# Slots of a mixture of experts interleaved in groups of four pages, and a later prefilling of them in runs of twelve rows

### What is the reference?

```python
x = x + _L0_conv_ref(_ln_c(x), Wq, bq, Wk, bk, Wv, bv, gamma)   # attention along rows and columns
t = _to_tokens(x)                                               # (8, 2304, 256)
t = t + _L0_ffn_ref(_ln_t(t), expert_sel, keys, values)

# _L0_ffn_ref, for tokens xt (T, 256), E = 32, H = 64, TOP_K = 2
sel = sigmoid(xt @ expert_sel.T)
sel_val, sel_idx = top_k(sel, TOP_K)
w = zeros((T, E)).at[arange(T)[:, None], sel_idx].add(sel_val)
h = relu(einsum('td,edh->teh', xt, keys))
out = einsum('teh,te,ehv->tv', h, w, values)
```

### Which lines change?

Within each group of four pages (PG) the rows are interleaved: row r of page g lies at 4r + g of the group, so that a page load reads four rows (4160 bytes) in one run for each partition. The slot number that the gate works out is turned into that order by integer operations on VectorE: five operations take the place of one copy, with three more waits between them. The prefilling writes twelve rows in one run for each partition, with the tail numbers in the matching order; `slots_dram` is rounded up to whole transfers. ScalarE issues it once the weights and the first two images have landed, instead of once the constants are set.

```diff
-    slots_d = nc.dram_tensor("slots_dram", (NPAGE * PAGE, ROW), F32, kind="Internal").ap()
+    slots_d = nc.dram_tensor("slots_dram", (-(-NPAGE // UN) * UN * PAGE, ROW), F32, kind="Internal").ap()
...
-            iota(x2t[:, 0:UN, C], [[PAGE, UN]], base=NA, channel_multiplier=1, **small).then_inc(tails_set, 1)
+            iota(x2t[:, 0:UN, C], [[1, UN]], base=NA, channel_multiplier=UN, **small).then_inc(tails_set, 1)
...
             act.wait_ge(tails_set, 2)
+            act.wait_ge(w_loaded, NW)
+            for p in range(2):
+                act.wait_ge(x_loaded[p], 16)
             for g in range(0, NPAGE, UN):
-                n = min(UN, NPAGE - g)
-                act.dma_start(slots_d[g * PAGE:(g + n) * PAGE, :].rearrange("(g p) n -> p g n", p=P),
-                              x2t[:, 0:n, :]).then_inc(prefilled, 16)
-            act.wait_ge(w_loaded, NW)
+                act.dma_start(slots_d[g * PAGE:(g + UN) * PAGE, :].rearrange("(p g) n -> p (g n)", p=P),
+                              x2t[:, 0:UN, :].rearrange("p g n -> p (g n)")).then_inc(prefilled, 16)
...
+                whole, at_row, at_page, low = (sloti[:, j] for j in range(4))
+                g.then(nc.vector.tensor_copy(whole, slotf[:]))
+                ts(at_row, whole, PAGE - 1, LOG_PG, ALU.bitwise_and, ALU.logical_shift_left)
+                g.then(ts(at_page, whole, LOG_PAGE, PG - 1, ALU.logical_shift_right, ALU.bitwise_and))
+                tt(low, at_row, at_page, ALU.bitwise_or)
+                g.then(ts(whole, whole, LOG_PAGE + LOG_PG, LOG_PAGE + LOG_PG, ALU.logical_shift_right, ALU.logical_shift_left))
                 if not isinstance(i, int) or i > 0:
                     dve.wait_ge(row_sent, i * SENT)
-                nc.vector.tensor_copy(slot[:], slotf[:]).then_inc(slot_ready, 1)
+                tt(slot[:], whole, low, ALU.bitwise_or).then_inc(slot_ready, 1)
...
-                    sp.dma_start(pages_in[:, q % RING], d.rearrange("(g p) n -> p g n", p=P)).then_inc(pages_loaded[q % RING], 16)
+                    sp.dma_start(pages_in[:, q % RING], d.rearrange("(p g) n -> p g n", p=P)).then_inc(pages_loaded[q % RING], 16)
```

More of the change, by code:

```diff
@@ L44, in build @@
     UN = 12
+    PG = 4
+    LOG_PAGE, LOG_PG = 7, 2
     HALF = TPB // 2
@@ L130, in build @@
         slotf = sb("slotf", [P, TPB, TOPK])
+        sloti = sb("sloti", [P, 4, TPB, TOPK], U32)
         slot = sb("slot", [P, TPB, TOPK], U32)
@@ L229, in build @@
         VSTEPS = 3
-        GSTEPS = 29
+        GSTEPS = 32
         SENT = 16 * TPB * TOPK
@@ L970, in build @@
         phase.close()
-        PG = 4
         RING = UN // PG
```

### Where does the old version spend its time?

The page is one execution under the profiler, slowest core; times in us unless marked ns, Lnnn a source line. Parts: engine busy times, 40 slices in busy tenths (PEclk is TensorE's granted clock), DMA queues, the critical chain, the costliest instruction groups (busy, mean ns, idle before and its releaser), DMA issues. The chain is left out here.

```text
span 1717.4 us, 28595 instructions
## 1 busy us (share of the span) xinstructions
PE 1284.7 (75%) x9604; PEld 1103.4 (64%) x9605; DVE 874.9 (51%) x2544; ACT 678.9 (40%) x1619; POOL 660.1 (38%) x655
## 2 busy tenths in 40 slices
PE   3003996996996996996996996960299888888883
PEld 3002975974974975975975965850188777777772
DVE  4004087377278278278278377351344545555553
ACT  0004515515515515425425434410066555555551
POOL 4000010630720720620710711616177766666672
PEclk9556897996996996996996996975699999999996
DMA  9993001301301301301401300302666988999998
GB/s 321 340 337 118 29 1 57 112 30 58 122 20 58 129 14 58 122 27 53 134 24 44 132 4 15 122 7 87 160 195 203 322 297 305 315 341 333 317 314 316
DMA packets 136785, 257.34 MB, mean 150 GB/s; under 512 B 15440, under 2 KB 101808, under 8 KB 133552
## 3 DMA queue, kind: packets, MB, share of 16 engines
q1 hardware_dynamic: 59184, 114.04, 21.2%
q0 software_dynamic: 29184, 80.32, 12.5%
q10 hardware_dynamic: 48304, 61.48, 10.8%
HBM read 113.51 MB, written 142.12 MB: 149 GB/s over the span
## 5 line engine op out<-in xcount | busy, mean ns | idle before, releaser
L339 POOL DMA_INDIRECT slots_dram<-x2t,slot x288 | 284.4, 988 | 484.3 <-DVE slot L832 391.3
L1084 POOL DMA_INDIRECT y_dram<-ybuf,y_to x320 | 308.3, 963 | 176.2 <-DVE ybuf L1213 102.4
L1213 DVE SCALAR_TENSOR_TENSOR ybuf<-bank,weight,pages_in 128x256 f32<-128x256 f32 x320 | 152.7, 482 | 179.3 <-PE bank L1123 179.0
L1123 PE MATMUL bank<-vals_sb,hT 128*128 x640 | 204.9, 403 | 32.6 <-issue 14.9
L487 PE MATMUL bank<-QK 98*96 98x96 f32 x384 | 68.4, 335 | 192.9 <-DVE QK L896 176.2
L1114 PEld LDWEIGHTS bank<-xT,key 128*128 128x128 f32 x1280 | 199.0, 196 | 18.6 <-ACT xT L1150 0.7
L1114 PE MATMUL bank<-xT,key 128*128 128x128 f32 x1280 | 200.2, 280 | 0.3 <-ACT xT L1150 0.3
L487 PEld LDWEIGHTS bank<-QK 98*96 98x96 f32 x384 | 57.9, 239 | 219.9 <-issue 138.9
L561 PE MATMUL bank<-PT,XT 96*128 96x96 f32 x1536 | 182.5, 274 | 0.0
L561 PEld LDWEIGHTS bank<-PT,XT 96*128 96x128 f32 x1536 | 177.8, 192 | 0.0
L345 POOL TENSOR_TENSOR sv<-sv,mhalf 128x18 f32<-128x18 f32 x8 | 26.0, 3247 | 324.4 <-DVE sv L742 324.4
(11 more groups left out here) (165 smaller groups left out, 2157.4 us busy)
## 6 DMA issues: line engine op xcount, KB each, us to landing
pages_in<-slots_dram SPq DMA_DIRECT2D x80, 520.0 KB
slots_dram<-x2t ACTq DMA_DIRECT2D x26, 1560.0 KB, 15.9
y_in<-y_dram SPq DMA_DIRECT2D x48, 768.0 KB, 8.3
XB<-in_x SPq DMA_DIRECT2D x8, 2304.0 KB, 8.7
out_dram<-o_out ACTq DMA_DIRECT2D x48, 384.0 KB, 3.0
R<-rsum_row SPq DMA_DIRECT2D x8, 1152.0 KB, 6.5
y_dram<-ybuf,y_to POOLq DMA_INDIRECT x320
slots_dram<-x2t,slot POOLq DMA_INDIRECT x288
```

The source lines that it names most:

```text
L339: nc.gpsimd.indirect_dma_start(out=slots_d, out_offset=bass.IndirectOffsetOnAxis(ap=slot[:, t, k:k + 1], axis=0), in_=x2t[:, t, :], in_off ...
L1084: nc.gpsimd.indirect_dma_start(out=y_d, out_offset=bass.IndirectOffsetOnAxis(ap=y_to[:, u % UN:u % UN + 1], axis=0), in_=ybuf[:, u % UN, : ...
L1123: nc.tensor.matmul(bank[6 + u % 2][:, 0:C], hT[:, u % XR, :], vals_sb[:, bass.ds(e, 1), :], start=True, stop=True).then_inc(y_ready, 1)
L1213: stt(ybuf[:, u % UN, :], bank[6 + u % 2][:, 0:C], weight[:, r, u % PG:u % PG + 1], pages_in[:, r, u % PG, 0:C], ALU.mult, ALU.add).then_i ...
```

### What were the times without the change?

| | before |
|---|---|
| time, median of 3 runs | 1716.06 us (1715.91 to 1724.21) |
| profiled execution: its time, its span | 1719.16 us, 1717.4 us |
| PE busy | 1284.7 us (75%) |
| DVE busy | 874.9 us (51%) |
| ACT busy | 678.9 us (40%) |
| POOL busy | 660.1 us (38%) |
| prefilling | 26 transfers of 1560.0 KB and one of 1040.0 KB |
| page loads | 80 transfers of 520.0 KB |

### What happened to the run time?

The edit saved 1.7% of the run time.

The changed kernel takes 1692.41 us, median of 4 runs (1686.99 to 1695.9), against 1715.99 before (1714.29 to 1724.21): ratio 0.9832, 95% interval 0.9808 to 0.9857. The two medians differ by 23.6 us, which alone is a ratio of 0.9863; the ratio 0.9832 stands for 29 us. Either way the gain is under 2%, and the time lies outside the forecast range of 1608 to 1680.

The account below looks back on a forecast made before the run. The prediction took ScalarE's instruction stream, held while issuing the prefilling, as the bound where the change acts first. From 1716 us it took 55 for the start and 15 for the last stage's page loads: 1646 us, range 1608 to 1680.

Parts of the forecast that it names:

- the mechanism at the start: ScalarE's prefilling issue: held by back pressure from a queue with room counted in packets; 3,456 instead of 40,960 release it earlier.
- the faster packets: Prefilling: early loads in 9216-byte packets ran at 424 GB/s against 337, so 43 MB need 101 to 128 us.
- the hold, forecast at 50 us: ScalarE's prefilling issue: held for the first 48%, about 50 us, free near 80, 57 us earlier.
- 1,800 packets: ScalarE's DMA queue: some 1.9 MB or 1,800 packets still queued at the last issue's end, assumed to fit again.
- The start: Prefilling: starts when the second image, issued near 22 instead of 33 us, lands near 31.
- 10 us for the short transfers: First image: its short transfers for the maxima may cost 10 us more beside the prefilling.
- 15 us for the page loads in 4160-byte runs: Last stage: half of the page loads' DMA saving falls on the path, estimated and taken as 15 us.
- the saving of 25 us: Last stage: page loads, 126 us of all DMA engines at 337 GB/s, might take 20% less in 4160-byte runs.
- The terms of the start: Prefilling and first image: earlier release less dearer short transfers, net gain 47 to 84 us, likeliest 55.
- that of the last stage: Last stage: page loads in longer runs gain 15 us, as PE and its weight loads wait for pages.
- the case in which the whole prefilling fits in the queue: ScalarE's prefilling issue: if all packets fit, ScalarE is free near 43, 94 us earlier.
- The rival that would have made the kernel slower: ScalarE's queue holds bytes, not packets: release only at 153, kernel 1732 us; slower by over 0.5% had chance 0.05.

### Why was the prediction wrong?

**The main cause of the gain, and of its small size.** ScalarE's stream is held while it issues the prefilling, and everything behind it waits. With packets of 12,480 instead of 1,040 bytes that hold fell from 130.35 to 69.83 us, but it began 27 us later, at 34.02, since the issue now waits for the weights and two images. Released at 103.88 instead of 137.44, the kernel gained 33.6 us less 4.9 us of longer waits for the short transfers that take the maxima of the scores to memory and back, 28.7 us in all; that stood at 27.4 us at the start of the second phase, and 23.2 us at the end of the span. That the hold and not the traffic is what costs was shown outright: with only eight of the 27 transfers issued ahead of the arithmetic and the rest spread over the first image, the same 43 MB and the same packets, ScalarE was let go at 42.60 us and the ratio to the kernel before was 0.953 instead of 0.9832, about 50 us.

**Right: the mechanism at the start, its direction, and the faster packets.** The forecast said that the queue's room is counted in packets, so that fewer and longer ones would let ScalarE go while megabytes are still to be moved. With the runs halved to 6,240 bytes, bytes and transfers unchanged, the hold grew from 69.83 to 85.09 us, as a count in packets gives, and the ratio to the kernel before went from 0.9832 to 0.9877. The prefilling ran at up to 424 GB/s where it had run at 337, as the forecast took from the early loads.
The Trainium skill, DMA: Bandwidth & Descriptors, section "Where 436 GB/s comes from", puts a ceiling of 435 GB/s on the 16 ports to on-chip memory; the traces' plateau near 424, 3% below it, agrees.

**Wrong: the hold, forecast at 50 us, was 69.8 (20 us of the miss).** This is the step that failed. The forecast read the room of the queue from the kernel before as 1,800 packets, from the megabytes that still flowed after the last issue ended, and took all of them as room for the changed kernel's packets too. Counted in the packet records, 2,048 were open, but 1,024 of them belonged to the very transfer whose issue was ending. The room for earlier transfers is 1,024 there and 1,008 in the changed kernel. With small transfers of 128 packets the own part is nearly nothing, so the hold lasts until 3,456 - 128 - 1,008 = 2,320 packets have moved: 29 MB at 424 GB/s, 68 us. The start was also missed by 3 us, 34 instead of 31.

**10 us for the short transfers came to 4.9, as the late release explains.** The transfers for the maxima, 36 KB out and 36 KB back, took 10.95 us of wait instead of 6.06. It was 17.99 us, 12 more, with the prefilling in full flow, as the forecast had it, and 6.18 us once it was over. The changed kernel issued them at 133.14 and 139.81 us, and its last prefilling packet ended at 138.9. So the late release, by luck, took 5 us off the miss. The transfers share the engines with the long packets but aren't held until these end: with the prefilling spread out they had landed by 88.5 us, and the last prefilling packet ended at 143.2.
The Trainium skill, DMA: Bandwidth & Descriptors, section "Queues, rings and completion order", says that a DMA engine takes turns between the queues at packet granularity. The traces agree as to the turns, since the small transfers got through in the middle of the prefilling; at what granularity they are taken no run here shows.

**Wrong: 15 us for the page loads in 4160-byte runs was nothing that could be measured.** With the page order of before put back and the prefilling left as changed, the ratio to the kernel before was 0.9841 against 0.9832, and the last stage, from the first to the last weighted page, took 445.0 us against 445.4. Already the sum was loose, as half of the saving of 25 us is 12.6 and not 15. Two steps of that term failed. The saving was forecast as 20% of the page loads' DMA time, from the rates of other packets; page packets took 11% less, 210 ns for 4160 bytes instead of 4 x 59.1, and the result loads' packets became 5% longer, so the DMA engines were freed for about 13 of 440 us (share 0.85 instead of 0.88) and not 25. And of those 13 us little or nothing came through, though DMA time does count in this stage: with two thirds of the result loads left out, 48 us of DMA time in the stage, it shrank by 28 us. By that measure 13 us should have given about 8. The traces leave room for 2 or 3: four kernels with the changed page order and all their result loads took 441.5 us for the stage on average (439.1 to 445.4), the two with the old order 443.1 and 445.0. In the waits the gain is seen, and a loss beside it: PE waited 4.7 us less for pages and its weight loads 5.2 us less, while VectorE waited 43.4 instead of 32.5 us until the scattered results had left their buffers. The four kernels with the changed order show 37.9 to 43.4 us there, the two with the old order 31.9 and 32.5. That the longer page packets make the scatter's packets wait for their turns would fit, but was only argued; no run separates it.

**The rest.** The terms of the start forecast 55 us and gave 28.7; that of the last stage forecast 15 and gave -2.3 between its first and last page. Of the 55, 8 us had no term: free 57 us earlier, less 10 for the short transfers, is 47, and the rest was a lean towards the case in which the whole prefilling fits in the queue. The integer operations on VectorE, six in the place of one copy, show no cost: with them taken out again, together with the new page order, the kernel was no faster. The rival that would have made the kernel slower, a queue that holds bytes, is refuted by 2.1 MB open before against 14.2 MB after. The added wait for the weights and the images was not judged in the forecast at all, beyond the later start: with it taken away the ratio was 0.9741 instead of 0.9832, about 1% that the change gives away.

### What carries over to other kernels?

A bulk transfer issued from an engine's own stream costs that engine's time as soon as more packets are open than the queue takes, here about 1,000 beside the transfer in hand (849 to 1,125 at the end of the last issue); make the packets long, issue only as many as fit ahead of the arithmetic, and put the rest between later instructions. When reading such a room from a trace, count packets by transfer and leave out the one being issued. Longer runs of one stream in a stage that three streams share need not shorten it: look at which wait grows as the other shrinks.

### What did the runs show of the hardware?

The room in ScalarE's DMA queue, beside the transfer being issued, was 849 to 1,125 packets when the last issue ended, for packets of 1,040, 6,240 and 12,480 bytes; with that transfer's own packets 2.1 to 14.2 MB were open. A packet's recorded time in the shared stage depends on the other streams: one of 4160 bytes took 210.1 ns, and 239.5 ns when the result loads' packets had 2048 instead of 6144 bytes. So leaving out some 64 us of one stream's recorded DMA time lowered the DMA time of the stage only from 374.9 to 326.5 us, 48 us in all.
